# Nine gathered edge columns for two tiles of nodes in place of ten, slot one-hots formed in the loop, in a vision tower's graph router

**Trace summary.** How to read it: one execution, slowest core, us unless ns; L and a number is a source line. 1 busy time by engine, 2 the same in 40 slices (tenths; PEclk the granted TensorE clock), 3 DMA queues, 4 the chain that set the end, 5 groups by cost and what they waited for, 6 DMA issues and landing times. The chain is left out here.

```text
span 899.7 us, 12066 instructions
## 1 busy us (share of the span) xinstructions
PE 573.7 (64%) x4179; PEld 341.4 (38%) x4179; DVE 582.3 (65%) x1272; ACT 267.7 (30%) x485; POOL 337.4 (37%) x387
## 2 busy tenths in 40 slices
PE   5427779666789764154665346561875774588886
PEld 4314446344566454022222122210874552422332
DVE  7976999999995675587556264637443336555663
ACT  1133223122224331033323031321015343365553
POOL 5023123122334222667774677750003210224344
PEclk9996555556689755565555655555556995579998
DMA  6100000000000003212121111100000000000001
GB/s 175 27 1 1 1 1 1 1 0 2 1 1 1 3 1 50 39 21 37 23 37 32 9 32 29 23 7 0 1 0 1 1 1 1 0 1 0 13 13 24
DMA packets 29161, 13.74 MB, mean 15 GB/s; under 512 B 22353, under 2 KB 26290, under 8 KB 28851
## 3 DMA queue, kind: packets, MB, share of 16 engines
q1 hardware_dynamic: 23858, 11.35, 5.0%
q0 software_dynamic: 5248, 1.68, 2.6%
HBM read 11.46 MB, written 1.55 MB: 14 GB/s over the span
## 5 line engine op out<-in xcount | busy, mean ns | idle before, releaser
L1423 POOL DMA_INDIRECT edge_src_row<-src_rows_dram,slot_src_index x160 | 173.5, 1084 | 57.4 <-issue 48.0
L600 POOL TENSOR_TENSOR wa_scores<-wa_scores,wa_max 128x512 f32<-128x512 f32 x32 | 37.1, 1160 | 160.9 <-DVE wa_max L781 160.9
L491 POOL TENSOR_TENSOR ln_xs<-xn,ln_stats 128x256 f32<-128x256 f32 x32 | 21.2, 672 | 153.5 <-DVE ln_stats L459 94.3
L645 PE MATMUL wa_s_ps<-wa_kbd,wa_qk 64*64 64x512 f32 x128 | 54.9, 945 | 27.4 <-issue 27.4
L544 PE MATMUL ln_pT<-ident,ln_xs 128*64 128x128 f32 (+1 forms) x112 | 27.7, 410 | 49.2 <-POOL ln_xs L491 48.5
L1537 PE MATMUL moe_h_ps<-xT,moe_w 65*128 65x512 f32 x64 | 57.0, 1041 | 0.0
L2016 POOL TENSOR_TENSOR moe_acc<-moe_acc,moe_weighted 128x512 f32<-128x512 f32 x28 | 37.8, 1349 | 47.4 <-DVE moe_weighted L1957 47.3
L1265 DVE TENSOR_TENSOR edge_e<-edge_src_row,edge_dst_row 128x40 f32<-128x40 f32 x16 | 3.2, 200 | 76.3 <-DMA edge_src_row<-src_rows_dram,slot_src_index 76.2
L1957 DVE SCALAR_TENSOR_TENSOR moe_weighted<-moe_y_ps,moe_b_cols,moe_G 128x512 f32<-128x512 f32 x32 | 24.0, 751 | 42.9 <-ACT moe_G L1930 40.7
L738 ACT ACTIVATE wa_probsT<-wa_t_ps 128x512 f32<-128x512 f32 x32 | 19.1, 597 | 105.9 <-PE wa_t_ps L653 105.9
L113 DVE TENSOR_TENSOR edge_scratch<-edge_scratch,last_dst_lo 128x3072 bf16<-128x3072 bf16 x28 | 49.0, 1751 | 0.0
(11 more groups left out here) (377 smaller groups left out, 1425.1 us busy)
## 6 DMA issues: line engine op xcount, KB each, us to landing
edge_onehot_T<-slot_lo_dram SPq DMA_DIRECT2D x16, 320.0 KB, 3.5
edge_src_row<-src_rows_dram,slot_src_index POOLq DMA_INDIRECT x160, 2.5
edge_scratch<-in_L_ffn_edge_index SPq DMA_DIRECT2D x2, 1024.0 KB, 6.1
xrow<-in_x SPq DMA_DIRECT2D x4, 256.0 KB, 7.9
out_h<-h SPq DMA_DIRECT2D x4, 256.0 KB, 2.6
moe_w<-in_L_ffn_W SPq DMA_DIRECT2D x3, 256.0 KB
src_rows_dram<-src_rows SPq DMA_DIRECT2D x1, 320.0 KB
moe_w<-in_L_ffn_W SPq DMA_DIRECT2D x2, 128.0 KB
```

The lines of the kernel that those rows point to most:

```text
L600: pool.tensor_tensor(sc[b][:], sc[b][:], bc(mx[b][:], WIN), ALU.subtract).then_inc(shifted, 1)
L645: ins = pe.matmul(s_ps[b][half], qk[b][half, 0, :], kbd[b][half])
L1423: pool.indirect_dma_start(gs[b][:, j, :], None, srow_dram, bass.IndirectOffsetOnAxis(edges.src_index[:, x:x + 1], axis=0))\
```

**Starting point.**

| | us |
|---|---|
| median of 3 runs | 905.33 |
| lowest and highest | 904.64, 906.4 |
| the profiled execution | 901.5 |
| its span, first to last instruction | 899.7 |
| GpSimd busy in the span | 337.4 |
| VectorE busy | 582.3 |
| TensorE matmuls busy | 573.7 |
| ScalarE busy | 267.7 |

**Computes.**

```python
a_src = (h * att_src).sum(-1)
a_dst = (h * att_dst).sum(-1)
e = leaky_relu(a_src[src] + a_dst[dst], negative_slope=0.2)
ee = exp(e - e_max[dst])
denom = segment_sum(ee, dst)
agg = segment_sum(h[src] * (ee / denom[dst]), dst) + b_gat
scores = layernorm(agg).mean over heads
```

**Change tried.** Two tiles share nine columns, 1152 places: the first tile of a pair starts at place 0, the second behind it (the prefix matmul adds the first tile's whole count by a matrix of ones). The first tile may lie in columns 0 to 4 (`NEAR`), the second in columns 3 to 8 (from `FAR`), so columns 3 and 4 are looked at for both: `fetch` and `sums` issue 5 + 6 matmuls. Target numbers in a slot run to 255. `match` becomes two operations, of five and of six columns. The slots' one-hots, now two of six columns per chunk, are formed in the router's loop, one chunk ahead (`spread`), and no longer in the list. Gathered rows have three buffers. GpSimd issues the general path's gathers after those of chunk 9. Counts use digits of 64 and 64 values, and two groups of output rows in place of four.

```diff
-PER = RC // TILES
-ROOM = PER * P
-RCH = 2 * PER
-RCHUNKS = RC // RCH
+RCH = 9
+RCHUNKS = TILES // 2
+SC = RCH * RCHUNKS
+NEAR, FAR, SIDE = 5, 3, 6
...
-    return max(0, math.floor(TILES - low)), min(TILES - 1, math.floor(TILES - max(0, high))) + 1
+    low, high = max(0, math.floor(TILES - low)), min(TILES - 1, math.floor(TILES - max(0, high))) + 1
+    return low // 2 * 2, (high + 1) // 2 * 2
...
+        pool.iota(self.iota_far[:], [[1, 1]], base=P, channel_multiplier=1,
+                  allow_small_or_imprecise_dtypes=True).then_inc(self.filled, 1)
+        pool.memset(self.ones[:], 1.0).then_inc(self.filled, 1)
...
-        self.after(dve, dve.scalar_tensor_tensor(inside, index, float(ROOM), inside, ALU.is_lt, ALU.mult))
+        self.after(dve, dve.tensor_scalar(src, key, 19, 1, ALU.arith_shift_right, ALU.bitwise_and))
+        self.after(dve, dve.tensor_copy(weight, src))
+        self.after(dve, dve.scalar_tensor_tensor(hi, weight, -1.0, hi, ALU.mult, ALU.add))
+        self.after(dve, dve.scalar_tensor_tensor(bucket, weight, -4.0 * P, index, ALU.mult, ALU.add))
+        self.after(dve, dve.scalar_tensor_tensor(inside, bucket, 5.0 * P, inside, ALU.is_lt, ALU.mult))
+        self.after(dve, dve.scalar_tensor_tensor(inside, bucket, -1.0 * P, inside, ALU.is_ge, ALU.mult))
...
-            wide = PER * (reach(j)[1] - reach(j)[0])
+            wide = RCH * (reach(j)[1] - reach(j)[0]) // 2
...
+        self.after(dve, dve.tensor_copy(self.near[:], by_chunk[:, :, 0:SIDE]))
+        self.after(dve, dve.tensor_scalar(self.far[:], by_chunk[:, :, FAR:RCH], -1.0 * P, None, ALU.add))
         dve.tensor_copy(self.slot_lo[:], digit).then_inc(self.decoded, 1)
-        dve.tensor_copy(self.slot_lo16[:], digit).then_inc(self.decoded, 1)
...
-        for c in range(RCHUNKS):
-            part = self.slot_lo16[:, RCH * c:RCH * c + RCH]
-            equal(dve, self.onehot[:, c], self.iota_rep[:], part).then_inc(self.onehot_ready, 1)
-            if c % 2 == 1:
-                yield
...
-        self.after(dve, dve.tensor_scalar(digit, node, 7, None, ALU.arith_shift_right))
+        self.after(dve, dve.tensor_scalar(digit, node, 6, None, ALU.arith_shift_right))
...
-            pe.matmul(self.bank[:, 2 * RC:2 * RC + TILES], self.lower[:], self.counts[:]).then_inc(self.prefixed, 1)
+            before = self.bank[:, 2 * RC:2 * RC + TILES]
+            pe.matmul(before, self.lower[:], self.counts[:], start=True, stop=False, skip_group_check=True)
+            pe.matmul(before[:, 1::2], self.ones[:], self.counts[:, 0::2], start=False, stop=True,
+                      skip_group_check=True).then_inc(self.prefixed, 1)
...
-    gathered = [mem.sem(f"edge_gathered{b}") for b in range(2)]
+    gathered = [mem.sem(f"edge_gathered{b}") for b in range(3)]
...
             def match(c):
                 dve.wait_ge(lo_loaded[c % 2], 16 * (c // 2 + 1))
-                dve.tensor_scalar(lo_row[c % 2][:], lo_row[c % 2][:], edges.iota_p[:, 0:1], None, ALU.is_equal)\
-                   .then_inc(lo_matched, 1)
+                dve.tensor_scalar(near_row[c % 2][:], lo_row[c % 2][:, 0:NEAR * P], edges.iota_p[:, 0:1], None,
+                                  ALU.is_equal).then_inc(near_matched, 1)
+                dve.wait_ge(near_matched, c + 1)
+                far = lo_row[c % 2][:, FAR * P:RCH * P]
+                dve.tensor_scalar(far, far, edges.iota_far[:, 0:1], None, ALU.is_equal).then_inc(lo_matched, 1)
+            def spread(c):
+                if c > 1:
+                    dve.wait_ge(summed, c - 1)
+                equal(dve, onehot[c % 2][0], edges.iota_rep[:], edges.near[:, c]).then_inc(near_ready, 1)
+                equal(dve, onehot[c % 2][1], edges.iota_rep[:], edges.far[:, c]).then_inc(far_ready, 1)
...
             match(1)
+            spread(0)
...
                     match(c + 2)
+                if c + 1 < RCHUNKS:
+                    spread(c + 1)
...
             def gather(c):
-                b = c % 2
-                if c > 1:
-                    pool.wait_ge(weighted, c - 1)
+                b = c % 3
+                if c > 2:
+                    pool.wait_ge(weighted, c - 2)
...
-                if c == MIDDLE:
+                if c == MIDDLE + 1:
                     pool.wait_ge(dst_stored, 16)
...
-                for j in range(RCH):
-                    x = RCH * c + j
-                    ins = pe.matmul(dst_ps[b][:, j].rearrange("p s f -> p (s f)"), lo_row[c % 2][:, j * P:(j + 1) * P],
-                                    table[:, 2 * c + j // PER].rearrange("p s f -> p (s f)"))
+                for j in range(RCH):
+                    rows, cols = dst_ps[b][:, j].rearrange("p s f -> p (s f)"), slice(j * P, (j + 1) * P)
+                    if j < NEAR:
+                        ins = pe.matmul(rows, near_row[b][:, cols], near, start=True, stop=j < FAR)
+                    if j >= FAR:
+                        ins = pe.matmul(rows, lo_row[b][:, cols], far, start=j >= NEAR, stop=True)
...
             def sums(c):
                 b = c % 2
+                pe.wait_ge(near_ready, c + 1)
+                pe.wait_ge(far_ready, c + 1)
                 pe.wait_ge(parts_ready, c + 1)
...
-                    g = j % 4 * TILES
+                    g = j % 2 * D
...
-            pe.wait_ge(edges.onehot_ready, RCHUNKS)
...
-            pe.matmul(count_sum, grouped, k.fold4[:], start=False, stop=False, skip_group_check=True)
+            for x in range(2):
+                pe.matmul(count_sum[x * D:(x + 1) * D], grouped, k.fold[:, x::2], start=False, stop=False,
+                          skip_group_check=True)
```

More of the change, by code:

```diff
@@ L416, in _ @@
             dve.wait_ge(folds, 1)
-            dve.tensor_tensor(k.fold4[:], k.fold[:, 0:TILES], k.fold[:, TILES:D], ALU.add)
             dve.wait_ge(picked, 3)
@@ L1020, in form @@
         row16, col16, high16, low16 = self.move16
-        self.after(dve, dve.scalar_tensor_tensor(col16, hi, float(PER), src, ALU.mult, ALU.add))
+        self.after(dve, dve.scalar_tensor_tensor(col16, hi, RCH / 2, src, ALU.mult, ALU.add))
         self.after(dve, dve.scalar_tensor_tensor(index, node, 1.0, inside, ALU.add, ALU.mult))
@@ L1049, in form @@
             yield
-        slots = self.bank[:, 0:2 * RC].rearrange("p (x c) -> p x c", x=2)
-        entry, digit = self.slot
+        slots = self.bank[:, 0:2 * SC].rearrange("p (x c) -> p x c", x=2)
+        entry, digit = (x[:, 0:SC] for x in self.slot)
+        weight = weight[:, 0:SC]
         dve.wait_ge(self.moved, FOUND_CHUNKS)
@@ L1190, in graph_router @@
     loop = Stage(mem)
-    gs = [loop.sb(f"edge_src_row{b}", [P, RCH, NSRC]) for b in range(2)]
     ad = [loop.sb(f"edge_dst_row{b}", [P, RCH, NDST]) for b in range(2)]
@@ L1257, in chunk @@
             def chunk(c):
[L1259 removed]
+                b, src = c % 2, gs[c % 3]
                 dve.wait_ge(dst_done, c + 1)
@@ L1263, in chunk @@
                 dve.wait_ge(dst_taken, c + 1)
-                dve.wait_ge(gathered[b], 16 * RCH * (c // 2 + 1))
-                dve.tensor_tensor(ee[b][:, 0], gs[b][:, :, W:NSRC], ad[b][:, :, 0:GH], ALU.add).then_inc(added, 1)
+                dve.wait_ge(gathered[c % 3], 16 * RCH * (c // 3 + 1))
+                dve.tensor_tensor(ee[b][:, 0], src[:, :, W:NSRC], ad[b][:, :, 0:GH], ALU.add).then_inc(added, 1)
                 dve.wait_ge(added, c + 1)
@@ L1515, in sums @@
                 b = c % 2
+                pe.wait_ge(near_ready, c + 1)
+                pe.wait_ge(far_ready, c + 1)
                 pe.wait_ge(parts_ready, c + 1)
-                for j in range(RCH):
-                    ins = pe.matmul(sum_ps[b][:, j // PER].rearrange("p s v -> p (s v)"),
-                                    edges.onehot[:, c, j // 2, :, j % 2], parts[b][:, j].rearrange("p s v -> p (s v)"),
-                                    start=j % PER == 0, stop=j % PER == PER - 1)
+                for t, first, last in ((0, 0, NEAR), (1, FAR, RCH)):
+                    for j in range(first, last):
+                        i = j - first
+                        ins = pe.matmul(sum_ps[b][:, t].rearrange("p s v -> p (s v)"), onehot[b][t][:, i // 2, :, i % 2],
+                                        parts[b][:, j].rearrange("p s v -> p (s v)"), start=j == first,
+                                        stop=j == last - 1)
                 ins.then_inc(summed, 1)
@@ L1527, in count @@
                 for j in range(CCH):
-                    g = j % 4 * TILES
-                    ins = pe.matmul(count_acc[g:g + TILES], chi[q][:, j // 2, :, j % 2], clo[q][:, j // 2, :, j % 2], start=False, stop=False,
+                    g = j % 2 * D
+                    ins = pe.matmul(count_acc[g:g + D], chi[q][:, j // 2, :, j % 2], clo[q][:, j // 2, :, j % 2], start=False, stop=False,
                                     skip_group_check=True)
@@ L1584, in graph_router @@
     loop.__exit__()
-    room = edges.onehot[:].rearrange("p c i q j -> p (c i q j)").bitcast(F32)
```

(1 more changed line is left out.)

76 lines of the change are left out of this document (43 added, 33 removed).

**Predicted.** GpSimd's gathers in the router's edge loop were taken as the bound; -20.0 + 1.6 - 6.3 - 12.0 + 1.2 + 0.6 + 0.3 = -34.6 us, from the median 905.33 to 870.7 us, range 858 to 884.

**Effect.** Faster: a run takes 4.1% less time than it did.

The changed kernel takes 869.25 us (median of four runs, 868.03 to 871.04), the kernel before beside it on the same chip 905.87. The ratio is 0.9587, 95% interval 0.9545 to 0.9628: 36.6 us faster, where 34.6 had been forecast. The profiled execution of the changed kernel took 871.04 us with a span of 869.2.

A forecast was written before the change was run, and what follows sets the result against it.

The forecast's parts named there:

- Fewer gathers: Router's edge loop on GpSimd: 16 chunks go from ten gather columns to nine, at 1.25 us each, -20.0 us.
- Third buffer: Start of the router's loop: GpSimd's 6.3 us stop before the third chunk, waiting for a buffer, goes; -6.3 us.
- Later path: Middle of the router's loop: GpSimd's stop for the general path's keys goes, -12.0 us; its trip-count load is exposed, +1.2.
- Stretching: Gathers in the router's loop delayed by VectorE's 16-bit operations: 22.4 us becomes 24, +1.6 us; ends 10 and 36.
- VectorE in the loop: VectorE's work per chunk of the router's loop grows 0.3 us, covered by the 5.4 us it waits per chunk.
- Rival B: Router's loop: another engine, TensorE, holds chunks at 14 us, so only start and middle are won; 888 us, chance 0.05.
- C: Router's loop: one-hots stop gathers in full, all 82.2 us of 16-bit work adding; slower, about 929 us, chance 0.03.
- A: Router's loop: one-hots moved there stretch the gathers more, 45 us in place of 24; 892 us, chance 0.10.
- D: General path in the router grows: a trip takes 14.5 us, two more make 900, three more level; chance 0.01.
- E: Router's loop: more gain, the gathers' stretch all but goes, to 8 us; 855 us, chance 0.09.
- Before the loop: List work inside window attention, ahead of the router's loop: more steps and copies less savings, +0.6 us.
- After the loop: Behind the router's loop: one more fold matmul, a quarter of 1.04 us, +0.3 us.

**Why the prediction was right.**

*Fewer gathers*, -20.0: right; put back, 20.4.

*Third buffer*, -6.3: right; taken away, the stop is 7.3 for 0.3 and the loop 7.0 longer.

*Later path*, -12.0, with +1.2 for the exposed load of the trip count: the first held (12.4 for 0.3, and 10.4 to 10.2 us of loop after what stretching gives back), with 0.74 us to spare where the sum had 0.35: in the kernels with doubled one-hots and with halved counts the keys came late, and GpSimd waited 1.0 us for them. The second was wrong. GpSimd passed its load in the ordinary 0.30 us gap, the low bound. VectorE's 1.12 us was no measure for it.

*Stretching*, +1.6: it was -1.8, and the way to it was wrong twice. The gather of 407.58 was read as lying under a compare and going free, so that these operations hold "not in full"; it had begun before the compare. And a share of 0.31 of all 16-bit time is no law: an added microsecond of compares cost 0.13 us at most where short ones were formed twice (2.0 for 15.3, and that through one gather) and 0.6 where they got longer (7.7 for 12.8). As a rule a gather is held by the rest of one operation. Where the estimate saw two near-equal sums (73.3 and 82.2 us), the traces have -10.2 from the digits, by a run of its own, and +8.4, by difference only, from the moved one-hots and the new phases. The "shorter runs" that the text weighed as a low end were the better half of the argument. That two effects of this size came out at a small sum, as the estimate had them, is luck. The small durations came out well: 948 ns for 952, 549 for 553; the two matches 0.83 us for 0.70, within their bounds.

*VectorE in the loop*, covered: right; 30.5 us of waits for rows are left. Rival B is out by the tenth gather (+20.4), C and A by 20.6 us of stretch; D: four general gathers, as before (its "three more" trips would have made 914, not level); E would need 8 us. C took the lock for one that adds all VectorE's time to the gathers; by the traces a gather pays only for the rest of an operation that it comes second to.

*Before the loop*, +0.6: by 270 us the reciprocal that closes a step of window attention stands 0.8 to 1.0 us later in the changed kernel's profile than in the two with the code of before, near the 1.2 that the list's steps less the move were given:

```profile
268.91 0.21 DVE L787 RECIPROCAL wa_rsum<-wa_o_ps 128x8 f32<-128x8 f32 x1
```

```profile
269.92 0.21 DVE L786 RECIPROCAL wa_rsum<-wa_o_ps 128x8 f32<-128x8 f32 x1
```

The rest of the 3.1 by the loop's start is within the spread between executions. By the first gathers of this one pair of profiles, 3.1 for 0.6, the sign of being wrong that the prediction named, the time ahead of 350 us off by more than 2, would be met; by the means, 1.5 for 0.6, it is not. *After the loop*, +0.3: too small to see beside 5 us of spread.

The loop then went by 39.4 us where -35.5 had been summed, and some 3.6 us by the means came back outside it, where 0.9 had been; the medians say 36.6 in all for 34.6. The prediction was right because its three large terms, 38 us, were single rows times a count or single stops. Its two weak terms erred to the same side, by 4.6 us, and that the time outside the loop took most of this back, so that 36.6 stands so near to 34.6, is luck.

**What to carry to other kernels.**

Where one engine's queue of fixed-price instructions sets a stretch, count them: price times number, and single stops with their releaser, predict to a microsecond. Where two engines disturb each other, don't take a share of the busy time: lay a few disturbed instructions beside the other engine's starts and ends, and see whether they end a constant time after something. Then test the rule on a kernel that it was not read from: here it held for the old digits and failed for the cut compares. And compare parts of the trace that hold only the edit; the whole kernel's time carried 5 us of spread ahead of the loop and 5 behind it.

**What the hardware showed that was not expected.**

Cutting an operation that blocks does not always open a door. Between compares of 0.95 us a held gather got in at the next boundary, with a single exception in the traces (3.36 us); between those of 0.55 and 0.35 us four and eleven were kept out for the whole run, up to 4.2 us in place of 0.94. A gather that is under way is not disturbed (the one of 464.52 took its 0.94 us with a compare begun 0.19 us into it): what VectorE does at its start counts. And a compare of 1536 elements with one 32-bit operand takes 1746 ns for 948, so it disturbs twice: it is longer, and the held gather waits for more of it.
